# Last layer of a graph network: two tiles for loaded sums and two for output rows, and its loop written out

## The chip, the cores and the metric

The kernel runs on one core of one Trainium2 chip. The metric is the device time of one execution in microseconds (us). Three timed runs of the kernel before gave 6300.57, 6303.4 and 6309.35 us, so the median is 6303.4 us.

## The reference

Four graph layers are applied to 6250 nodes with 128 features; 106,250 edges carry messages. After each layer the input is added and every row is normalised. What matters here is the fourth layer:

```
msgs = edge_val[:, None] * x[edge_dst]
h1 = segment_sum(msgs, edge_src, num_segments=n)
degree = segment_sum(edge_val, edge_src, num_segments=n)
h1 = h1 / (degree[:, None] + 1e-06)
h = concatenate([x, h1], axis=1)
x = _layernorm(x + h @ W)
```

Here `_layernorm` subtracts a row's mean and divides by the root of its variance plus 1e-5. All of it is float32.

## The kernel before

The nodes are padded to 49 blocks of 128 rows; `X` holds all of them in the on-chip memory. Five engines run programs of their own and meet only at semaphores. Three sparse layers and an edge network with an MLP come first. They and the scatter of the last layer take up the kernel until some 6196 us. In that scatter GpSimd adds rows of weighted messages to three copies of the sums in device memory (`sums_d`, line 591); three copies, so that additions to one row do not follow each other too closely.

The change concerns what follows the scatter: the dense end of the last layer. It walks over the 49 blocks in 7 groups of 7 blocks (`GROUPS`, `GROUP`), so one group is a tile of 128 partitions by 896 columns. A group g goes through these steps:

- SyncE, `load_sums(g)` (lines 508 to 513): waits until VectorE has reduced group g-1 (`sums_used`), then issues three transfers of 448 KB each, one per copy of the sums, into the tile `SG`. There is one `SG`.
- VectorE, `mean_rows(g)` (lines 1313 to 1324): adds the three copies (line 1316, a reduction over 2688 columns into `S1`), copies the group's rows of `X` to `T` (line 1321), and multiplies the sum by one over the degree into `TX` (line 1322). Before the two writes it waits until TensorE has turned group g-1.
- TensorE, `turn_last(g)` (lines 1672 to 1678): transposes the 14 blocks of `T` and `TX` into PSUM.
- ScalarE, `evacuate_last(g)` (lines 866 to 870): copies both results to `XT` and `HT`.
- TensorE (lines 1682 to 1688): 28 matrix products of 128x128 with the two halves of the weights, into PSUM banks 0 and 1. It waits for VectorE to have read the banks' last contents (`product_read`).
- VectorE, `result(g)` (lines 1326 to 1331): waits for the product and for `out_stored`, the landing of group g-1's output rows, and adds `X` to the product into tile `A` (line 1329); then `statistics` (lines 1125 to 1133) finds mean and variance of `A`.
- GpSimd (lines 603 to 605): reciprocal root of the variance (line 552), then minus mean times that (line 557).
- ScalarE, `finish(g)` (lines 872 to 876): normalises `A` in place, 7 instructions (line 765), and issues the 448 KB store of it to the output from its own DMA queue (line 875).

VectorE's order is fixed: mean_rows(0), then for each g from 0 to 5 mean_rows(g+1) and result(g), and at last result(6). ScalarE's is evacuate_last(0), then evacuate_last(g+1) and finish(g), and at last finish(6). TensorE's is turn, products, turn, products. All of these are hardware loops (`Fori`) whose waits compute their values from the loop's register.

`SG` lies in `space`, the memory in which gathered rows were kept before: 8192 columns, of which `SG` takes the first 2688. `rooms` holds five tiles of one group each: `A`, `T`, `TX`, the room of `XT`, and `B`, which only the MLP of the layer before uses.

Of the kernel before, what the change touches and what calls it, by code (L numbers as in the profile page):

```python
# [16 lines left out]
P = 128  # L17
# [4 lines left out]
GROUP = 7  # L22
GROUPS = BLOCKS // GROUP
SPAN = GROUP * P
# [14 lines left out]
TABLES = 3  # L39
# [8 lines left out]
def gnn_program(nc, x, edge_attr_t, first_dst, dst_t, src_t, weight_t, w0_t, w1, w2, e_w1, e_w2, e_w3,  # L48
                e_wd1, e_wd2, w_last, row_vectors, e_b1, e_b2, e_bd1, out):
    f32, bf16, i32, u32 = mybir.dt.float32, mybir.dt.bfloat16, mybir.dt.int32, mybir.dt.uint32  # L50
    ALU = mybir.AluOpType
    ACT = mybir.ActivationFunctionType
    AX = mybir.AxisListType
    ds = bass.ds

    with ExitStack() as ctx:
# [3 lines left out]
        def sem(name):  # L60
            return ctx.enter_context(nc.semaphore(name))
# [57 lines left out]
        def in_space(at, *shape):  # L119
            n = shape[0] * shape[1]  # L120
            return space[:, at:at + n].rearrange("p (a b) -> p a b", b=shape[1])
# [5 lines left out]
                       .rearrange("p (a b) -> p a b", b=P) for n in range(3)]  # L127
        PQ = in_space(0, GROUP, 2 * P)
        HD = in_space(0, 4, SPAN)
        SG = in_space(0, TABLES, SPAN)  # L130
        S1 = acc[:, 0:SPAN]
        IX = [sb(f"IX{b}", [P, HALF], i32) for b in range(2)]
        rows3 = [sb(f"rows3{b}", [3, HALF * P], bf16) for b in range(2)]
# [35 lines left out]
        A, T, TX, XT_room, B = (rooms[:, n * GROUP:(n + 1) * GROUP, :] for n in range(5))  # L169
# [95 lines left out]
        r_ready = sem("r_ready")  # L265
        scattered = [sem(f"scattered{j}") for j in range(TABLES)]
        r_free = sem("r_free")
        sums_in = sem("sums_in")
        sums_used = sem("sums_used")
        out_stored = sem("out_stored")  # L270

        block = ctx.enter_context(nc.Block())

# [58 lines left out]
        def x_group(g):  # L332
            return X[:, ds(g * GROUP, GROUP), :]
# [40 lines left out]
        def _(sp):  # L374
# [131 lines left out]
            for j in range(TABLES):  # L506
                sp.wait_ge(scattered[j], 16 * len(range(j, STEPS * BATCH, TABLES)))
            def load_sums(g):
                sp.wait_ge(sums_used, g)
                for t in range(TABLES):  # L510
                    rows = sums_d[t][0:NODES, :].rearrange("(b p) d -> p b d", p=P)
                    sp.dma_start(SG[:, t, :].rearrange("p (a b) -> p a b", b=P),
                                 rows[:, ds(g * GROUP, GROUP), :]).then_inc(sums_in, 16)

            load_sums(0)
            with sp.Fori(1, GROUPS) as g:
                load_sums(g)
            sp.wait_ge(out_stored, 16 * GROUPS)


        @block.gpsimd
        def _(pool):
            nc.gpsimd.iota(iotaI, pattern=[[1, P]], base=0, channel_multiplier=0).then_inc(made_iota, 1)
            nc.gpsimd.iota(iopI[:], pattern=[[0, 1]], base=0, channel_multiplier=1).then_inc(made_iota, 1)
            nc.gpsimd.memset(srcI[:, CHUNKS:CHUNKS_AHEAD], 0).then_inc(made_iota, 1)
            nc.gpsimd.memset(minus_half[:], -0.5).then_inc(made_iota, 1)
            pool.wait_ge(made_iota, 4)

            def gather_half(k, table, used, i, b):
                pool.wait_ge(idx_ready[k][b], i + 1)  # L530
                if used is not None:
                    pool.wait_ge(used[b], i)
                elif not (type(i) is int and i == 0):
                    pool.wait_ge(h1_product, i * 4 + (2 * b - 2))
                pool.sem_inc(gate["pool"], 1)
                for j in range(HALF):
                    pool.indirect_dma_start(  # L537
                        G[b][:, j, :], None, table,
                        bass.IndirectOffsetOnAxis(ap=IX[b][:, j:j + 1].bitcast(u32), axis=0),
                    ).then_inc(gathered[k][b], 16)  # L540

            def gathers(k, table, used):
                for b in range(2):
                    gather_half(k, table, used, 0, b)
                with pool.Fori(1, ITERATIONS) as i:
                    for b in range(2):
                        gather_half(k, table, used, i, b)

            def rsqrt(s, n, z):

                pool.wait_ge(var_ready[s], n + 1)
                nc.gpsimd.tensor_tensor(rstd[z][:], var[z][:], minus_half[:, 0:GROUP], ALU.pow).then_inc(root_ready[s], 1)

            def shifts(s, n, g, z):

                pool.wait_ge(root_ready[s], n + 1)
                nc.gpsimd.tensor_tensor(shift[:], minus_mean[:], rstd[z][:], ALU.mult).then_inc(shift_ready[s], 1)

            gathers(0, x, scaled)
            pool.wait_ge(t_stored[0], 16 * UNITS)  # L560
            gathers(1, table1, summed[1])
            pool.wait_ge(t_stored[1], 16 * UNITS)
            gathers(2, table2, summed[2])
            for b in range(2):
                pool.wait_ge(p_stored[b], stores(b, 2))
            gathers(3, table_p, None)
            rsqrt(3, 0, 0)

            def mlp_part(g):
                rsqrt(3, g + 1, 0)  # L570
                rsqrt(4, g * 2, 1)
                rsqrt(4, g * 2 + 1, 1)
                shifts(4, g * 2 + 1, g, 1)

            with pool.Fori(0, GROUPS - 1) as g:
                mlp_part(g)
            rsqrt(4, 2 * GROUPS - 2, 1)
            rsqrt(4, 2 * GROUPS - 1, 1)
            shifts(4, 2 * GROUPS - 1, GROUPS - 1, 1)


            pool.wait_ge(zeroed, 16 * TABLES * ZERO_PARTS)
            def scatter_batch(i, q):

                t = i * ROUND + q
                pool.wait_ge(r_ready, t + 1)
                for j in range(BATCH):
                    table, before = (q * BATCH + j) % TABLES, (q * BATCH + j) // TABLES
                    pool.wait_ge(scattered[table], i * (16 * ROUND * BATCH // TABLES) + 16 * before)
                    pool.sem_inc(gate["pool"], 1)  # L590
                    pool.indirect_dma_start(  # L591
                        sums_d[table],
                        bass.IndirectOffsetOnAxis(ap=RX[q % 2][:, j:j + 1].bitcast(u32), axis=0),
                        R[q % 2][:, j, :], None, compute_op=ALU.add,
                    ).then_inc(scattered[table], 16)
                pool.sem_inc(r_free, 1)

            with pool.Fori(0, ROUNDS) as i:
                for q in range(ROUND):
                    scatter_batch(i, q)  # L600
            for q in range(STEPS - ROUNDS * ROUND):
                scatter_batch(ROUNDS, q)
            with pool.Fori(0, GROUPS) as g:
                rsqrt(5, g, 0)
                shifts(5, g, g, 0)

# [2 lines left out]
        def _(act):  # L609
# [151 lines left out]
            def normalise(to, source, s, g, z):  # L761

                act.wait_ge(shift_ready[s], g + 1)
                for j in range(GROUP):
                    last = nc.scalar.activation(to[:, j, :], source[:, j, :], ACT.Identity,
                                                bias=shift[:, j:j + 1], scale=rstd[z][:, j:j + 1])
                return last
# [102 lines left out]
                nc.scalar.copy(HT[:], bank(4, 2)[:, 0:SPAN]).then_inc(acc_set[4], 1)  # L870

            def finish(g):
                normalise(A, A, 5, g, 0).then_inc(t_ready[4], 1)
                act.wait_ge(t_ready[4], g + 1)
                act.dma_start(out.rearrange("(b p) d -> p b d", p=P)[:, ds(g * GROUP, GROUP), :], A[:]
                              ).then_inc(out_stored, 16)

            evacuate_last(0)
            with act.Fori(0, GROUPS - 1) as g:
                evacuate_last(g + 1)  # L880
                finish(g)
            finish(GROUPS - 1)
# [3 lines left out]
        def _(dve):  # L886
# [425 lines left out]

            def mean_rows(g):

                dve.wait_ge(sums_in, g * (16 * TABLES) + 16 * TABLES)
                nc.vector.tensor_reduce(S1, SG.rearrange("p t n -> p n t"), axis=AX.X, op=ALU.add
                                        ).then_inc(sums_used, 1)
                dve.wait_ge(sums_used, g + 1)
                dve.wait_ge(turned[4], g)
                dve.sem_inc(gate["dve"], 1)  # L1320
                nc.vector.tensor_copy(T[:], x_group(g))
                nc.vector.tensor_tensor(TX[:], blocks_of(S1), along(per_degree[:, ds(g * GROUP, GROUP)]), ALU.mult
                                        ).then_inc(tx_ready, 1)
                dve.wait_ge(tx_ready, g + 1)

            def result(g):
                dve.wait_ge(product[4], g + 1)
                dve.wait_ge(out_stored, g * 16)
                nc.vector.tensor_tensor(A[:], D, x_group(g), ALU.add).then_inc(product_read[4], 1)
                dve.wait_ge(product_read[4], g + 1)  # L1330
                statistics(5, A[:], 0, True)

            mean_rows(0)
            with dve.Fori(0, GROUPS - 1) as g:
                step.enter(g, 2)
                mean_rows(g + 1)
                result(g)
                step.leave(GROUPS - 1)
            result(GROUPS - 1)


# [388 lines left out]
```

## Time and profile before

| | us |
|---|---|
| median of three timed runs | 6303.4 |
| the profiled execution's own time | 6316.93 |
| its span, first to last instruction | 6315.1 |
| first load of sums issued | 6195.94 |
| first line 1329 (result of group 0) begins | 6218.78 |
| last line 1329 (result of group 6) begins | 6303.68 |

The profile's times are places on the time line of one execution, in us from the first instruction. A row of the time line has start, duration, engine, line, operation, the names it writes and reads, and in brackets how long its engine had been idle and what ended the wait. The granted clock of TensorE is given as a share of full speed: 0.50 is 1.2 GHz and 1.00 is 2.4 GHz. The DMA share is the mean busy share of the core's 16 DMA engines; records that overlap can bring it above one.

### The profile page before, as it was taken

Reading aid. Unit: us, or ns where it says so; the run is one execution under the profiler, and the core shown is the slowest. Engines: PE = TensorE matmul, PEld = TensorE weight load, DVE = VectorE, ACT = ScalarE, POOL = GpSimd, SP = SyncE. Lnnn points to the kernel's source line nnn. Section 1 sums busy time; section 2 is a strip of 40 time slices with the busy share of each in tenths; the row PEclk is TensorE's granted clock in tenths of the full one; section 3 lists DMA queues with packets and bytes.
Section 4 is the critical chain, followed back from the end, with each engine's and each line's share of the span. In section 5 each row is a group of like instructions: output and inputs, shape, how many; then the busy total and the mean of one; then the engine's idle time right before and its main releaser. Section 6 shows DMA issues by size and latency. Waiting matters only on the chain.

```text
span 6315.1 us, 88013 instructions
## 1 busy us (share of the span) xinstructions
PE 4057.6 (64%) x21135; PEld 3392.0 (54%) x21135; DVE 2954.0 (47%) x6723; ACT 1029.1 (16%) x3122; POOL 4489.8 (71%) x4210
## 2 busy tenths in 40 slices
PE   3343345666666655555568888888866666666663
PEld 3333334566666533333357888887644445454443
DVE  5555555555555565555555555555631112112113
ACT  2222223000000100000021111111322222222222
POOL 7777775677777677777756777776158888888882
PEclk7665656655555655556579999999765555555556
DMA  4111111111111211111125555554035555555553
GB/s 156 52 52 52 52 52 55 51 51 51 51 52 52 65 53 52 53 52 52 53 85 150 150 150 152 150 154 125 12 58 72 70 72 72 69 72 73 69 69 90
DMA packets 553803, 484.83 MB, mean 77 GB/s; under 512 B 101081, under 2 KB 480345, under 8 KB 553762
## 3 DMA queue, kind: packets, MB, share of 16 engines
q0 software_dynamic: 226304, 272.90, 21.4%
q1 hardware_dynamic: 321074, 208.24, 11.2%
q10 hardware_dynamic: 6384, 3.21, 0.2%
q8 instruction: 18, 0.29, 0.0%
q14 instruction: 23, 0.19, 0.0%
HBM read 399.56 MB, written 84.39 MB: 77 GB/s over the span
## 4 chain that ended last, share of the span: by engine, by line
DMA 31%; POOL 24%; PE 24%; issue 15%; ACT 3%; DVE 2%; ACTq 1%; DVEq 0%; POOLq 0%; SPq 0%
POOL space L537 19%; DMA sums<-R,RX 16%; PE ps L1399 7%; DMA space<-table,IX 7%; POOL sums L591 4%; DMA space<-in_x,IX 4%; DMA space<-table_p,IX 3%; PE ps L1551 2%; PE ps L1552 2%; PE ps L1561 2%; PE ps L1570 2%; PE ps L1550 2%; ACT space L637 2%; PE ps L1620 1%; PE ps L1433 1%
## 5 line engine op out<-in xcount | busy, mean ns | idle before, releaser
L537 POOL DMA_INDIRECT space<-table,IX x1664 | 1582.7, 951 | 614.9 <-issue 535.0
L1399 PE MATMUL ps<-space 128*128 128x128 f32 x4992 | 1141.1, 421 | 1088.8 <-ACT space L637 574.7
L1399 PEld LDWEIGHTS ps<-space 128*128 128x128 f32 x4992 | 1068.3, 325 | 1158.5 <-issue 867.2
L591 POOL DMA_INDIRECT sums<-R,RX x832 | 1287.9, 1548 | 275.0 <-issue 225.9
L1002 DVE TENSOR_TENSOR acc<-acc,ps 128x128 f32 x2496 | 717.0, 287 | 934.5 <-PE ps L1399 676.9
L537 POOL DMA_INDIRECT space<-table_p,IX x832 | 785.1, 944 | 352.1 <-issue 262.7
L537 POOL DMA_INDIRECT space<-in_x,IX x832 | 789.1, 948 | 271.4 <-issue 265.1
L1650 PE MATMUL ps<-Mw,ET 128*128 128x128 f32 x1664 | 428.2, 438 | 490.9 <-ACT Mw L839 490.9
L1303 DVE TENSOR_TENSOR ET<-ps,srcF 128x512 f32<-128x512 f32 x208 | 143.9, 692 | 1178.4 <-PE ps L1650 1172.7
L1650 PEld LDWEIGHTS ps<-Mw,ET 128*128 128x128 f32 x1664 | 368.0, 326 | 550.7 <-ACT Mw L839 412.2
L615 ACT COPY IX<-srcI 128x8 int32 (+1 forms) x418 | 81.3, 195 | 2758.0 <-DMA space<-table,IX 2004.7
L1640 PEld LDWEIGHTS ps<-space,OT 128*128 128x128 f32 x1664 | 367.1, 325 | 175.8 <-issue 175.8
L1640 PE MATMUL ps<-space,OT 128*128 128x128 f32 x1664 | 427.6, 438 | 4.1 <-DMA space<-table_x 4.1
L953 DVE TENSOR_TENSOR space<-ps,dloc 128x1024 f32<-128x1024 f32 x312 | 380.3, 1220 | 26.6 <-DVE acc L1002 24.8
L1551 PE MATMUL ps<-space,EW 128*128 128x128 f32 x1664 | 335.8, 285 | 0.0
L1552 PE MATMUL ps<-OT,space 128*128 128x128 f32 x1664 | 335.7, 285 | 0.0
L1550 PE MATMUL ps<-ident,space 128*128 128x128 f32 x832 | 246.1, 296 | 129.4 <-DMA space<-table_p,IX 105.6
L1209 DVE TENSOR_TENSOR acc<-acc,ps 128x128 f32 x832 | 235.1, 283 | 200.4 <-DVE acc L1209 115.0
L986 DVE TENSOR_TENSOR H<-ps,srcF 128x512 f32<-128x512 f32 x208 | 143.9, 692 | 343.5 <-PE ps L1399 312.7
L786 ACT ACTIVATE H<-ps,eb 128x512 f32<-128x512 f32 x208 | 143.0, 688 | 941.9 <-PE ps L1552 898.3
L1378 PEld LDWEIGHTS ps<-ET,space 128*128 128x128 f32 x1568 | 291.5, 286 | 5.3 <-DVE ET L979 5.3
L1378 PE MATMUL ps<-ET,space 128*128 128x49 f32 x1568 | 289.1, 360 | 5.2 <-DVE ET L979 5.2
(199 smaller groups left out, 5490.6 us busy)
## 6 DMA issues: line engine op xcount, KB each, us to landing
space<-in_edge_attr_t SPq DMA_DIRECT2D x104, 512.0 KB
space<-table_q SPq DMA_DIRECT2D x832, 64.0 KB
space<-table_x SPq DMA_DIRECT2D x832, 64.0 KB
space<-table,IX POOLq DMA_INDIRECT x1664, 2.5
space<-in_x,IX POOLq DMA_INDIRECT x832, 2.5
space<-table_p,IX POOLq DMA_INDIRECT x832
sums<-R,RX POOLq DMA_INDIRECT x832, 3.3
sums<-zeros SPq DMA_DIRECT2D x30, 320.0 KB, 4.7
```

Of the source, the lines that this page charges most:

```text
L537: pool.indirect_dma_start(G[b][:, j, :], None, table, bass.IndirectOffsetOnAxis(ap=IX[b][:, j:j + 1].bitcast(u32), axis=0),).then_inc(gath ...
L591: pool.indirect_dma_start(sums_d[table], bass.IndirectOffsetOnAxis(ap=RX[q % 2][:, j:j + 1].bitcast(u32), axis=0), R[q % 2][:, j, :], None ...
L953: nc.vector.tensor_tensor(O[b], over(iota_ps, HALF), along(dloc[:, at]), ALU.is_equal).then_inc(onehot[k][b], 1)
L1002: step.go(nc.vector.tensor_tensor(acc[:, ds(starts[j], P)], acc[:, ds(starts[j], P)], bank(2 * b, 2)[:, j * P:(j + 1) * P], ALU.add))
L1209: step.go(nc.vector.tensor_tensor(acc[:, ds(n0, P)], acc[:, ds(n0, P)], bank(5 + s % 2)[:, j * P:(j + 1) * P], ALU.add))
L1378: mm(bank(6)[:, 0:BLOCKS], low_hot[b][:, j, :] if j < HALF else low_hot9, block_hot[b][:, j, :], start=False, stop=False)
L1399: last = mm(bank(2 * b, 2)[:, j * P:(j + 1) * P], rows[:, j, :], O[b][:, j, :], start=True, stop=True)
L1550: mm(to, G[b][:, q * BATCH + j, :], ident[:], start=True, stop=False, is_transpose=True)
L1551: mm(to, EW1[:, 0, :], Gw[b][:, q * BATCH + j, :], start=False, stop=False)
L1552: last = mm(to, Win[b][:, q * BATCH + j, :], OT[par][:, j, :], start=False, stop=True)
L1640: last = mm(bank(2 + par)[:, j * P:(j + 1) * P], OT[par][:, j, :], Win[b][:, q * BATCH + j, :], start=True, stop=True)
L1650: last = mm(bank(4 + par)[:, j * P:(j + 1) * P], ET[par][:, j, :], Mw[par][:, j, :], start=True, stop=True)
```

## The change

`SG` becomes two tiles in `space` that groups use in turn, each with its own semaphore, and the load of group g waits for the reduction of group g-2. The output rows of odd groups go to tile `B`, those of even groups to `A`, again with a semaphore each, and the result of group g waits for the store of group g-2. Two waits are added: before VectorE writes the statistics of group g, it waits for GpSimd's shift of group g-1; before GpSimd computes the root of group g, it waits until ScalarE has normalised group g-1. The loops of SyncE, GpSimd, ScalarE and VectorE over the groups are unrolled; TensorE's is not changed.

```diff
-        SG = in_space(0, TABLES, SPAN)
+        SG = [in_space(b * TABLES * SPAN, TABLES, SPAN) for b in range(2)]
...
             def load_sums(g):
-                sp.wait_ge(sums_used, g)
+                if g >= 2:
+                    sp.wait_ge(sums_used, g - 1)
                 for t in range(TABLES):
                     rows = sums_d[t][0:NODES, :].rearrange("(b p) d -> p b d", p=P)
-                    sp.dma_start(SG[:, t, :].rearrange("p (a b) -> p a b", b=P),
-                                 rows[:, ds(g * GROUP, GROUP), :]).then_inc(sums_in, 16)
-
-            load_sums(0)
-            with sp.Fori(1, GROUPS) as g:
+                    sp.dma_start(SG[g % 2][:, t, :].rearrange("p (a b) -> p a b", b=P),
+                                 rows[:, g * GROUP:(g + 1) * GROUP, :]).then_inc(sums_in[g % 2], 16)
+
+            for g in range(GROUPS):
                 load_sums(g)
-            sp.wait_ge(out_stored, 16 * GROUPS)
+            for b in range(2):
+                sp.wait_ge(out_stored[b], 16 * len(range(b, GROUPS, 2)))
...
-            with pool.Fori(0, GROUPS) as g:
+            for g in range(GROUPS):
+                if g >= 1:
+                    pool.wait_ge(t_ready[4], g)
                 rsqrt(5, g, 0)
                 shifts(5, g, g, 0)
...
             def finish(g):
-                normalise(A, A, 5, g, 0).then_inc(t_ready[4], 1)
+                rows = (A, B)[g % 2]
+                normalise(rows, rows, 5, g, 0).then_inc(t_ready[4], 1)
                 act.wait_ge(t_ready[4], g + 1)
-                act.dma_start(out.rearrange("(b p) d -> p b d", p=P)[:, ds(g * GROUP, GROUP), :], A[:]
-                              ).then_inc(out_stored, 16)
+                act.dma_start(out.rearrange("(b p) d -> p b d", p=P)[:, g * GROUP:(g + 1) * GROUP, :], rows[:]
+                              ).then_inc(out_stored[g % 2], 16)
...
-            with act.Fori(0, GROUPS - 1) as g:
+            for g in range(GROUPS - 1):
...
-                dve.wait_ge(sums_in, g * (16 * TABLES) + 16 * TABLES)
-                nc.vector.tensor_reduce(S1, SG.rearrange("p t n -> p n t"), axis=AX.X, op=ALU.add
+                dve.wait_ge(sums_in[g % 2], (g // 2 + 1) * (16 * TABLES))
+                nc.vector.tensor_reduce(S1, SG[g % 2].rearrange("p t n -> p n t"), axis=AX.X, op=ALU.add
...
             def result(g):
                 dve.wait_ge(product[4], g + 1)
-                dve.wait_ge(out_stored, g * 16)
-                nc.vector.tensor_tensor(A[:], D, x_group(g), ALU.add).then_inc(product_read[4], 1)
+                if g >= 2:
+                    dve.wait_ge(out_stored[g % 2], g // 2 * 16)
+                rows = (A, B)[g % 2]
+                nc.vector.tensor_tensor(rows[:], D, x_group(g), ALU.add).then_inc(product_read[4], 1)
                 dve.wait_ge(product_read[4], g + 1)
-                statistics(5, A[:], 0, True)
+                if g >= 1:
+                    dve.wait_ge(shift_ready[5], g)
+                statistics(5, rows[:], 0, True)
...
-            with dve.Fori(0, GROUPS - 1) as g:
-                step.enter(g, 2)
+            for g in range(GROUPS - 1):
                 mean_rows(g + 1)
                 result(g)
-                step.leave(GROUPS - 1)
```

## Rows read from the trace of the kernel before

**Rows 1.** Waits of the last stretch: engine, line, waited for: us, times, longest

```profile
DVE rooms L1329 <- DMA out_x<-rooms: 36.6, 6, 7.7
DVE acc L1316 <- DMA space<-sums: 49.4, 3, 44.0
PE ps L1685 <- DVE rooms L1329: 21.3, 4, 6.2
```

**Rows 2.** Chain that ended last, 6233.5 to 6250: start, us, what

```profile
6233.81 1.10 DVE rooms L1329
...
6239.27 2.82 ACT rooms L765 x7
...
6242.24 7.11 DMA out_x<-rooms
...
6249.49 1.10 DVE rooms L1329
```

**Rows 3.** Time line: VectorE in groups 0, 3 and 4, TensorE's last products of group 0

```profile
6202.86 3.23 DVE L1316 TENSOR_REDUCE acc<-space 128x896 f32<-128x2688 f32 x1 [43.96 <-DMA space<-sums]
...
6218.06 0.39 PE L1686 MATMUL ps<-WL,V 128*128 128x128 f32 x2
...
6218.78 1.09 DVE L1329 TENSOR_TENSOR rooms<-ps,X 128x896 f32<-128x896 f32 x1 [0.67 <-PE ps L1686]
...
6253.23 3.23 DVE L1316 TENSOR_REDUCE acc<-space 128x896 f32<-128x2688 f32 x1 [0.16 <-issue]
6256.75 0.63 DVE L1321 COPY rooms<-X 128x896 f32 x1 [0.28 <-DVE acc L1316]
6257.30 1.08 DVE L1322 TENSOR_TENSOR rooms<-acc,per_degree 128x896 f32<-128x896 f32 x1
```

**Rows 4.** Time line of ScalarE and its DMA queue, groups 4 to 6

```profile
6261.79 0.91 ACT L869 COPY rooms<-ps 128x896 f32<-128x896 f32 x1 [4.05 <-PE ps L1677]
...
6291.91 0.91 ACT L869 COPY rooms<-ps 128x896 f32<-128x896 f32 x1 [2.54 <-PE ps L1677]
...
6297.87 2.80 ACT L765 ACTIVATE rooms<-rooms,shift,rstd 128x128 f32<-128x128 f32 x7 [4.25 <-POOL shift L557]
6300.84 0.38 ACTq L875 DMA_DIRECT2D out_x<-rooms  x1
```

**Rows 5.** Time line, group 6: VectorE, and TensorE's first and last products

```profile
6288.91 1.09 DVE L1322 TENSOR_TENSOR rooms<-acc,per_degree 128x896 f32<-128x896 f32 x1
...
6293.68 0.49 PE L1685 MATMUL ps<-WL,rooms 128*128 128x128 f32 x2 [1.88 <-ACT V L870]
...
6296.68 0.39 PE L1686 MATMUL ps<-WL,V 128*128 128x128 f32 x2
...
6303.68 1.09 DVE L1329 TENSOR_TENSOR rooms<-ps,X 128x896 f32<-128x896 f32 x1 [7.67 <-DMA out_x<-rooms]
```

**Rows 6.** Stretches: busy us of PE, PEld, DVE, ACT, POOL; clock, DMA share, GB/s

```profile
6235.00:6241.20 6.20, 6.15 (x28) 6.05 (x28) 5.57 (x18) 1.93 (x5) 1.68 (x2) 0.50 0.00 0
6244.50:6250.50 6.00, 0.01 (x1) 0.00 (x0) 1.01 (x1) 1.71 (x2) 0.00 (x0) 0.79 0.77 215
6251.30:6254.70 3.40, 3.40 (x17) 3.40 (x17) 3.05 (x14) 0.00 (x0) 1.48 (x1) 0.50 0.00 0
6225.10:6227.70 2.60, 0.14 (x2) 0.00 (x0) 2.31 (x3) 1.98 (x6) 0.00 (x0) 0.97 0.08 23
6286.90:6290.00 3.10, 0.35 (x4) 0.16 (x2) 2.81 (x3) 2.47 (x7) 0.00 (x0) 1.00 0.00 0
6197.00:6203.00 6.00, 0.00 (x0) 0.00 (x0) 0.14 (x1) 0.00 (x0) 0.00 (x0) 0.50 0.87 229
6262.00:6264.00 2.00, 0.00 (x0) 0.00 (x0) 0.00 (x0) 1.51 (x2) 0.00 (x0) 1.00 1.14 341
```

**Rows 7.** Waits of VectorE over the whole kernel that no event explains

```profile
DVE acc L1002 <- issue: 8.7, 5, 5.4
DVE ET L1303 <- issue: 5.7, 1, 5.7
```

More of the change, by code:

```diff
@@ L267, in gnn_program @@
         r_free = sem("r_free")
-        sums_in = sem("sums_in")
+        sums_in = [sem(f"sums_in{b}") for b in range(2)]
         sums_used = sem("sums_used")
-        out_stored = sem("out_stored")
+        out_stored = [sem(f"out_stored{b}") for b in range(2)]
         block = ctx.enter_context(nc.Block())
```

## The prediction

> **What bounds the kernel now.** I read the views from the end backwards, because the diff touches only what follows the scatter. The waits of that stretch come first [rows 1]: VectorE waits 36.6 us, 6 times, at line 1329 for the output store (out_x), up to 7.7 us each; that is once for every group but group 0. TensorE's products then wait on line 1329, 21.3 us in 4 of the groups, so it is late because VectorE was. The chain of waits says the same [rows 2]: line 1329 at 6233.81, statistics, root on GpSimd, seven normalising instructions on ScalarE (2.82 us), the store (7.11 us), and line 1329 again at 6249.49. One lap takes 15.7 us, and nearly half is a store that nothing but the single tile `A` makes anyone wait for. The loads of sums held VectorE 49.4 us, but 44.0 of these are the wait for the scatter and the first load; two waits with 5.4 us are left [rows 1].
>
> The seven results run from 6218.78 [rows 3] to 6303.68 [rows 5]: 84.9 us in 6 laps, 14.15 each on average (without a load beside it the store is shorter, so the last two laps are). What lies behind the last start of line 1329 is 6315.10 - 6303.68 = 11.4 us, and the change leaves it as it is. So the whole gain or loss must come out of the 84.9 us and of what happens before 6218.78.
>
> **VectorE's own lap.** From line 1329 at 6249.49 [rows 2] to the next reduction at 6253.23 [rows 3] are 3.74 us: result and statistics. From that reduction to the end of line 1322 (6257.30 + 1.08 = 6258.38) are 5.15 us: mean_rows. With 0.07 us for the hand-over to line 1329, which I estimate from the like gap in the chain (line 1322 to its successor has no wait in it), VectorE alone needs 8.96 us per group.
>
> **TensorE's lap beside it.** With line 1322 done, TensorE turns 14 blocks, ScalarE copies twice, TensorE multiplies 28 times, then line 1329 may start. At full clock: line 1322 ends at 6290.00 [rows 5], the first copy starts at 6291.91 [rows 4], so 1.91; copy to first product 6293.68 - 6291.91 = 1.77; products to 6297.07, so 3.39 [rows 5]; from the last product's end, 6218.45, to line 1329, 6218.78, 0.33 [rows 3]. Sum 7.4 us. At the lower clock, 1.2 GHz, the first leg is 6261.79 - 6258.38 = 3.41 [rows 3, 4] and the products take 6.2 [rows 6], the row with 0.50 and x28; sum 11.7 us.
>
> **What the double buffer of rows gives.** Line 1329 of group g now waits for the store of g-2. A result starts the lap; its store is issued 8.43 us later (6242.24 - 6233.81), and takes 7.1 [rows 2], so tile A is free 15.5 us after the start, and it is wanted after two laps, 17.9 us. The store wait goes, with 2.4 us to spare. What is late next is VectorE itself: 8.96 us per lap against 7.4 of TensorE's chain at full clock. After result(0), five laps of 8.96 bring result(5), 44.8 us. Result(6) has no mean_rows ahead of it; it waits for the chain from line 1322, 7.4 - 0.07 = 7.3 us. Sum 52.1 instead of 84.9: 32.8 us less.
>
> **What the double buffer of sums gives.** Load g+2 is issued behind reduction g, as load g+1 was. From the first issue to the reduction it took 6202.86 - 6195.94 = 6.9 us; it now has two laps less one reduction, 14.7 us, to land. It would be needed: without it each lap would be reduction to reduction at least 3.23 + 6.9 or more, 10 us and up. At the head it gains nothing: the second reduction could start earlier, but line 1329 of group 0 waits for TensorE, whose last product ends at 6218.45 [rows 3], not for VectorE.
>
> It may cost something there. Loads 0 and 1 are now issued back to back, and reduction 0 is on the path (it leads to turn, copies, products, line 1329). If the second load's packets were served only behind the first's, the cost is 0; if they shared evenly, both would need about twice the bytes: 2.75 MB at the 341 GB/s of a busy stretch is 8.1 us, plus 0.9 to get going (6.9 less 1.38 MB at 229 GB/s), against 6.9: 2.1 us; at the first load's own 229 GB/s it is 12.0 + 0.9 - 6.9 = 6.0 [rows 6]. A gain is excluded, as no byte of load 0 comes earlier. I take 1 us. The Trainium skill ("DMA: Bandwidth & Descriptors", arbitration and HWDGE ordering) says that a DMA engine consumes one queue's descriptors in ring order and takes turns only between queues. By that the cost is 0, and 32.8 would stand one microsecond higher in my sum; no row here has two loads in flight on one queue.
>
> **Traffic.** One lap moves 4 x 448 KB = 1.84 MB; at 341 GB/s that is 5.4 us, at 229 it is 8.0 [rows 6]. Both lie under 8.96, so the DMAs don't take over, but a store that crosses a load may be longer than 7.1. Up to 9.5 is free.
>
> **The new waits.** The shift of group g-1 is ready some 2 us after VectorE wrote the variance, while VectorE is in mean_rows (5.15 us); statistics of g come later still. Behind this wait only VectorE's own statistics would queue. GpSimd's wait for the normalised rows of g-1: they are ready 6239.27 + 2.82 - 6233.81 = 8.3 us after line 1329 [rows 2], and the root of g is asked for at 8.96 + 3.6 = 12.6; for the last group, 7.3 + 3.6 = 10.9. Both cost nothing; if the cover were gone, ScalarE's finish and the store would slip by the same amount, and these have 2.4 us.
>
> **The unrolled loops.** Register arithmetic goes, but the gap in which it stood before the reduction is 0.16 us [rows 3]; at most 6 x 0.1 gained. Against it stands straight-line code that is executed once and must be fetched. The trace has waits of VectorE that nothing explains, the longest 5.7 and 5.4 us [rows 7], at the beginnings of new parts. Bounds: -0.6 (a gain) to two such stalls, 11 us; I take 1 us, because most new code in these rows ran with no wait of that kind. The Trainium skill ("Runtime: NRT & Kernel Launch", instruction fetch mechanics) has the sequencer prefetch sequential code and stall on taken branches instead; by it this term would be 0 or a small gain.
>
> **The clock.** It decides between 7.4 and 11.7. TensorE would be busy 1.6 + 3.4 = 5 of 8.96 us, with two gaps of about 2 us. The trace has it keep 1.00 over an idle 3.1 us at 6286.9 and nearly all of one at 6225.1 (0.97 over 2.6 us, then low), lose it within 6 idle us at 6244.5, and stay at 0.50 through 3.4 us of full work at 6251.3, rising only then [rows 6]. So most laps would be at the full clock, some partly not. VectorE's lap leaves 8.96 - 7.3 = 1.6 us: a slow turn (1.5 more) hides, slow products (2.8 more) show by 1.2. One or two such laps: I take 1.3 us.
>
> **Sum.** -32.8 + 1 + 1 + 1.3 = -29.5 us. The profiled execution's own time is 6316.93 for a span of 6315.1; it becomes 6287.4. It lies 13.5 us over the median of the three runs, 6303.4, and I put the gain on that: 6273.9 us, 0.47% less.
>
> **Rivals.**
>
> *A: the clock stays low (TensorE becomes the bound), 15%.* For it: it was at 0.50 at the beginning of most product runs. Then each lap is 3.41 + 1.77 + 6.2 = 11.4 us, six are 68.3, and 16.6 less 2 for head and code are gained: 6289. Against it: the denser work. The Trainium skill ("TensorE: Matmul & The Clock Gate", HAM oscillation) describes waits between bursts that send the clock down for every burst; the row with 6 idle us agrees, those with 2.6 and 3.1 hardly.
>
> *B: stores and loads get in each other's way, 7%.* If a store takes 12 us, tile A is free after 20.4 us and the lap is 10.2; 5 x 10.2 + 7.3 = 58.3, a gain of 26.6 less 3.3: 6280. For it: two loads may be in flight with a store. Against: the 7.1 us was measured beside a load.
>
> *C: slower, 3%.* VectorE's unrolled code stalls on its way in, once per group, where the loop's body had to come only once. At 5.7 us a stall [rows 7], seven cost 40 us, more than the gain of 32.8, and with the other terms the kernel lands near 6312; it decides from six stalls on. Two or three stalls (5%) give 6285 to 6290. Against it: the parts that are already straight-line show few such waits.
>
> *D: the change does something else, 2%.* Its description speaks of a bias moved to VectorE and of MLP tiles; the diff holds neither, so I give these nothing. If the gain were cut somewhere I have not looked, the time would stay near 6303.
>
> **Chances.** The forecast has 68%, A 15%, B 7%, few stalls 5%, C 3%, D 2%. A measurement of this kernel can tell about 0.2%, 12.6 us, from no change. Forecast, A and B are all beyond it; A by 2 us only, so a third of it counts as no change. Faster 0.89, same 0.08, slower 0.03. The range starts at 32.8 + 0.6 gained with 6 us for the scatter of the runs, 6264, and ends a little past A, 6290.
>
> **What would show it.** In the profile after, the span from the first to the last line 1329 is near 54 us, with laps of 9.0 and a last one of 7.4; line 1329 waits for TensorE or not at all, not for out_x; the reductions follow line 1133 with 0.2 us; VectorE is busy over 85% of the laps. A shows as laps of 11.4 with clock 0.50. B shows as waits for out_x or sums that remain. C shows as idle VectorE put down to issue. If the first result begins later than 6218.8 as seen from the first load (22.8 us), loads 0 and 1 shared. I am wrong if the laps stay over 12 us.

## The result, and the profile after

The changed kernel takes 6267.4 us in the median of five runs (6262.59 to 6277.04) against 6304.4 for five runs of the kernel before (6300.57 to 6311.98): a ratio of 0.994, 95% interval 0.9925 to 0.9955, 37 us less. The forecast was 6273.9 us, 29.5 less, in a range of 6264 to 6290.

The two profiled executions differ by more: the span falls from 6315.1 to 6260.3 us, 54.8 us. Only part of it is the change's. The tail, from the first load of sums to the end, was 119.2 us before (6315.1 - 6195.94) and is 82.2 after (6260.3 - 6178.11): 37.0 us. The rest, 17.8 us, is no more than the difference in one stage, the one with the MLP, whose code is the same in both: 18.2 us. The stage is taken from the first copy of line 759 (762 after) to the first scatter of the last layer. These are its rows, first before, then after (columns: busy us and number of PE, PEld, DVE, ACT and POOL; granted clock; DMA share; GB/s):

```profile
4414.20:4652.90 238.70, 190.77 (x844) 134.08 (x845) 140.26 (x518) 77.36 (x138) 32.50 (x28) 0.76 0.06 19
```

```profile
4414.40:4634.90 220.50, 166.15 (x835) 110.82 (x836) 140.41 (x518) 76.97 (x136) 32.54 (x29) 0.87 0.07 21
```

VectorE has the same work (518 instructions, 140 us), TensorE does the same matmuls (844 and 835 of them recorded) in 25 us less, at clock 0.87 instead of 0.76. The runs below show that this comes and goes with the execution, for kernels with one and the same code too. The tail alone is compared from here on.

The waits of the tail after, answering to [rows 1] (engine, line, waited for: us, times, longest):

```profile
DVE acc L1320 <- DMA space<-sums: 44.4, 1, 44.4
PE ps L1691 <- ACT V L873: 12.6, 7, 1.8
DVE rooms L1335 <- PE ps L1692: 7.0, 2, 3.5
```

Line 1335 is what line 1329 was. It no longer waits for out_x at all, where it did for 36.6 us, and the reductions wait for a load once, at the start. What is left are two waits for TensorE, in the first and the last group. VectorE's time line, groups 3 and 4, then 6:

```profile
6224.74 1.09 DVE L1335 TENSOR_TENSOR rooms<-ps,X 128x896 f32<-128x896 f32 x1
...
6228.22 3.23 DVE L1320 TENSOR_REDUCE acc<-space 128x896 f32<-128x2688 f32 x1
6231.63 0.63 DVE L1325 COPY rooms<-X 128x896 f32<-128x896 f32 x1 [0.17 <-DVE acc L1320]
6232.17 1.08 DVE L1326 TENSOR_TENSOR rooms<-acc,per_degree 128x896 f32<-128x896 f32 x1
6233.29 1.09 DVE L1335 TENSOR_TENSOR rooms<-ps,X 128x896 f32<-128x896 f32 x1
...
6248.83 1.09 DVE L1335 TENSOR_TENSOR rooms<-ps,X 128x896 f32<-128x896 f32 x1 [3.43 <-PE ps L1692]
```

From one line 1335 to the next are 8.55 us, and the only idle gap that its rows name in them is 0.17 us: VectorE is the bound. The same as stretches of about one lap, of groups 1, 2 and 4:

```profile
6207.42:6216.20 8.78, 6.41 (x42) 5.82 (x42) 8.25 (x21) 4.52 (x9) 1.68 (x2) 0.81 0.75 210
6216.20:6225.00 8.80, 5.38 (x44) 4.96 (x45) 8.38 (x21) 4.52 (x9) 1.68 (x2) 1.00 0.77 219
6233.70:6242.40 8.70, 5.29 (x46) 4.86 (x45) 8.28 (x21) 4.52 (x9) 1.68 (x2) 1.00 0.17 53
```

VectorE is busy 8.3 of 8.7 us, and the clock is at its upper level in all laps but one.

### The profile page after: what moved, and what is told of

Its sections match the earlier page's. It is cut to its first block, busy times and chain, and to the rows that moved or that the text cites. A ratio compares the mean times of both kernels' runs of the same rounds, so it can differ in the third digit from the quotient of the medians.

```text
span 6260.3 us, 87865 instructions
## 1 busy us (share of the span) xinstructions
PE 3932.3 (63%) x21133; PEld 3273.0 (52%) x21135; DVE 2954.3 (47%) x6723; ACT 1027.8 (16%) x3122; POOL 4488.7 (72%) x4210
## 4 chain that ended last, share of the span: by engine, by line
DMA 31%; POOL 24%; PE 22%; issue 16%; DVE 3%; ACT 2%; ACTq 1%; DVEq 0%; another core or an unknown queue 0%; POOLq 0%; SPq 0%
POOL space L538 19%; DMA sums<-R,RX 17%; PE ps L1405 7%; DMA space<-table,IX 7%; POOL sums L592 4%; DMA space<-in_x,IX 4%; DMA space<-table_p,IX 3%; PE ps L1557 3%; PE ps L1558 2%; PE ps L1567 2%; PE ps L1576 2%; PE ps L1556 2%; ACT space L640 2%; PE ps L1439 1%; PE ps L1544 1%
## 5 line engine op out<-in xcount | busy, mean ns | idle before, releaser
L1204 DVE TENSOR_TENSOR H<-ps,minus_b 128x512 f32<-128x512 f32 x208 | 143.9, 692 | 300.2 <-PE ps L1567 292.7
L1392 PE MATMUL ps<-rows,pick_src 3*128 3x512 bf16 x208 | 110.0, 529 | 271.8 <-DVEq L1010 263.5
```

## The experiments

For every kernel the tail is read from one profiled execution; the ratio of the timed runs to the kernel before on the same chip is given with its 95% interval, except for the two kernels that ran only once (the second load late, and the two additions alone). One tail by itself says little about a few us: the changed kernel's own was 82.2 us in one execution and 89.2 in another, as shown further down. "Lap" is from one result addition (line 1329 or its successor) to the next.

**The loops alone**

```diff
-            with dve.Fori(0, GROUPS - 1) as g:
-                step.enter(g, 2)
+            for g in range(GROUPS - 1):
```

(and in the same way those of SyncE, ScalarE and GpSimd, in the kernel before)

> The kernel before with its four group loops written out and nothing else changed. The changed kernel's VectorE lap was 8.55 us where I had worked out 8.96 from the loop's rows. Theory 1: the 0.41 us is the loops' register arithmetic; here it sits in the lap that the store closes, so line 1329 to line 1329 falls from 15.7 to about 15.3 us and the whole tail (first load of sums to the end, 119.2 us) by 2 to 4 us: about 6301. Rival: the 0.41 us came with the double buffers and not with the loops; then the tail stays at 119 us, 6304. Second rival, from my prediction: straight-line code must be fetched and stalls VectorE; then waits put down to issue of some 5 us appear and the tail is longer.

The tail is 115.8 us, 3.4 less. The ratio is 0.9992 (0.9981 to 1.0004), which by itself can't be told from 1. These are VectorE's rows: its second reduction and first result, then one lap:

```profile
6208.28 3.23 DVE L1316 TENSOR_REDUCE acc<-space 128x896 f32<-128x2688 f32 x1 [4.99 <-DMA space<-sums]
...
6213.35 1.09 DVE L1329 TENSOR_TENSOR rooms<-ps,X 128x896 f32<-128x896 f32 x1
...
6243.06 1.09 DVE L1329 TENSOR_TENSOR rooms<-ps,X 128x896 f32<-128x896 f32 x1 [6.80 <-DMA out_x<-rooms]
...
6246.54 3.23 DVE L1316 TENSOR_REDUCE acc<-space 128x896 f32<-128x2688 f32 x1
6249.94 0.63 DVE L1321 COPY rooms<-X 128x896 f32<-128x896 f32 x1 [0.17 <-DVE acc L1316]
...
6258.14 1.09 DVE L1329 TENSOR_TENSOR rooms<-ps,X 128x896 f32<-128x896 f32 x1 [6.57 <-DMA out_x<-rooms]
```

From line 1329 to the reduction are 3.48 us, where [rows 2, 3] had 3.74, and the gap ahead of line 1321 is 0.17 instead of 0.28: the same as in the changed kernel. So the shorter lap of VectorE comes from writing out the loops, not from the buffers. It is not what shortens this tail, though, for here the store still closes the laps. Of the 3.4 us, 0.8 lie ahead of the first result (22.06 us after the first load instead of 22.84), 0.7 between the results and the issue of their stores (mostly 8.3 us instead of 8.4), and 1.9 between that issue and the next line 1329, where the store lands; why it landed sooner no run shows. No wait of the kind that code fetching would leave appeared in the tail.

**Two tiles for rows, one for sums**

```diff
-        SG = [in_space(b * TABLES * SPAN, TABLES, SPAN) for b in range(2)]
+        SG = [in_space(0, TABLES, SPAN) for b in range(2)]
...
-                if g >= 2:
-                    sp.wait_ge(sums_used, g - 1)
+                if g >= 1:
+                    sp.wait_ge(sums_used, g)
```

> The changed kernel with one tile of sums for all groups (load g+1 waits for reduction g, as before), two tiles for rows, loops written out. Theory 1: without the second tile of sums the lap is reduction (3.23) plus load; with 6.9 us for a load alone and more beside a store it is 10.2 to 11.5 us against 8.55, so the tail is 82.2 + 6 x 2 to 3 = 93 to 99 us and the time 6279 to 6285. Rival: loads that follow each other are quicker than the first one (5 to 5.5 us), the second tile of sums was not needed, and the tail is within 2 us of 82.2.

The tail is 94.3 us; 0.9955 (0.9941 to 0.997). All six reductions after the first wait for the load; two of them:

```profile
6227.90 3.23 DVE L1320 TENSOR_REDUCE acc<-space 128x896 f32<-128x2688 f32 x1 [3.13 <-DMA space<-sums]
...
6238.30 3.23 DVE L1320 TENSOR_REDUCE acc<-space 128x896 f32<-128x2688 f32 x1 [1.75 <-DMA space<-sums]
```

Reduction to reduction is 9.8 to 12.0 us. With the store's wait gone the load takes its place. Once the rows have two tiles, the second tile of sums is worth 12.1 us against the changed kernel's tail of 82.2, and 5.1 against its other one, 89.2.

**Two tiles for sums, one for rows**

```diff
-                if g >= 2:
-                    dve.wait_ge(out_stored[g % 2], g // 2 * 16)
-                rows = (A, B)[g % 2]
+                if g >= 1:
+                    dve.wait_ge(out_stored[(g - 1) % 2], ((g - 1) // 2 + 1) * 16)
+                rows = A
```

> The changed kernel with one tile for rows, whose store every next result waits for, two tiles for sums, loops written out. Theory 1: the store closes the lap, as before: 8.2 us from line 1329 to the issue of the store plus 7.1 beside a load or 2.7 alone; tail 112 to 117 us against 119.2, 6297 to 6302. Rival: with the sums loaded ahead the store no longer shares the DMAs with a load and takes 2.7 us each time, laps of 11 us; tail near 98 us, 6284.

The tail is 113.9 us; 0.9986 (0.9975 to 0.9996). Laps beside a load are 15.2 to 15.7 us (15.0 to 16.0 before), and the three without one are 11.2; before there were two such laps. The second tile of sums alone gives 1.9 us on top of the unrolled loops' 3.4: 2.6 from the first result to the last, less 0.7 ahead of the first, where TensorE's products ran at the lower clock. The rival was wrong for three of the laps: the load is still issued behind a reduction that comes just before the store, so they still meet. Loops 3.4, loops with sums 5.3, loops with rows 24.9, all together 37.0: the parts don't add, because the two waits lay over one another. Each of these is one execution's tail, so the single parts are known to a few us only.

**The second load late**

```diff
+                if g == 1:
+                    sp.wait_ge(sums_in[0], 16 * TABLES)
```

> The changed kernel, but SyncE issues the second load of sums only when the first has landed. From the first issue to the first reduction the changed kernel took 7.11 us, the one before 6.92. Theory 1: loads on one queue are served in turn, so here it is also 6.9 to 7.1 us and the tail stays at 82 us (the second load, landing near 14 us after the first issue, is wanted at about 12, which costs VectorE nothing because TensorE holds result 0). Rival: the loads shared; then the first reduction comes clearly sooner, by 1 us or more.

The first reduction comes 6.93 us after the first issue, against 7.11 in the changed kernel: two loads in flight cost the first 0.2 us, not the 1 us that I took. But the tail is 89.0 us, 6.8 more. Only 1.3 of it lie ahead of the first result (22.1 us instead of 20.8), where TensorE's products ran at the lower clock for longer. From the first result to the last are 55.4 us instead of 50.0, in laps that the edit doesn't touch.

```profile
6225.53:6234.07 8.54, 4.83 (x42) 4.39 (x39) 8.12 (x20) 4.52 (x9) 1.68 (x2) 1.00 0.69 194
6234.07:6245.11 11.04, 9.21 (x45) 8.82 (x46) 8.13 (x21) 4.52 (x9) 1.68 (x2) 0.54 0.70 202
6245.11:6253.65 8.54, 4.82 (x42) 4.39 (x39) 8.12 (x20) 4.51 (x9) 1.68 (x2) 1.00 0.00 0
```

At clock 1.00 the lap is VectorE's, 8.54 us. At 0.54 TensorE needs 9.2 us for 42 transposes and products and the lap is 11.04.

**A busier TensorE**

```diff
                 turn_last(g)
+                for _ in range(8):
+                    mm(bank(6)[:, 0:P], ident[:], ident[:], start=True, stop=True)
...
                 last.then_inc(product[4], 1)
+                for _ in range(8):
+                    mm(bank(6)[:, 0:P], ident[:], ident[:], start=True, stop=True)
```

> The changed kernel with 16 products more per group on TensorE, 8 behind the transposes and 8 behind the 28 products, written to a PSUM bank that nobody reads: they fill the two gaps of some 2 us. In the changed kernel's profile all laps of results but one had clock 0.8 to 1.00 and took 8.55 us (tail 82.2); in the kernel with the late second load, same code in the laps, laps with clock 0.54 and 0.64 took 11.0 and 9.4 us (tail 89.0). Theory 1: those are the clock's, and a busier TensorE keeps 1.00: all laps 8.55 us, tail 81 to 83, and timed runs that scatter less. Rival: the clock falls whatever TensorE does, and then the filler makes slow laps longer (12 us or more); tail 85 to 95.

Between the first result and the last every lap is at clock 1.00, the five with a reduction in them 8.54, 8.78, 8.55, 8.54 and 8.55 us. TensorE is busy all the time:

```profile
6217.10:6225.60 8.50, 8.48 (x77) 8.29 (x76) 8.11 (x20) 4.51 (x9) 1.71 (x2) 1.00 0.06 15
6260.00:6268.10 8.10, 8.08 (x72) 7.89 (x72) 3.40 (x19) 4.24 (x9) 1.68 (x2) 1.00 0.19 57
```

The price is in the last lap, 8.0 us instead of 7.0, because there TensorE is the bound and works through the filler, and ahead of the first result (21.5 us instead of 20.8), where the first filler ran at the lower clock and held up the products. The tail is 84.0 us, 1.8 over the changed kernel's best. Its timed runs scatter as widely as the others' (6267.77 to 6284.57), though I had expected less; the MLP's stage, 235.2 us in this profile, has no filler, which may be why. The ratio is 0.9942 (0.9923 to 0.9962).

**Two additions for the reduction**

```diff
-                nc.vector.tensor_reduce(S1, SG[g % 2].rearrange("p t n -> p n t"), axis=AX.X, op=ALU.add
-                                        ).then_inc(sums_used, 1)
+                step(nc.vector.tensor_tensor(S1, SG[g % 2][:, 0, :], SG[g % 2][:, 1, :], ALU.add))
+                nc.vector.tensor_tensor(S1, S1, SG[g % 2][:, 2, :], ALU.add).then_inc(sums_used, 1)
```

> The changed kernel with the reduction over three copies (3.23 us) replaced by two additions of 896 columns (line 1329, an addition of the same size, takes 1.09). Theory 1: VectorE's own work bounds the laps at full clock, so they fall by 1.0 us to 7.5 and the tail by 5 to 6 us where the clock is high; where it is low TensorE bounds and nothing is gained. Rival: another engine or the DMAs bound at 8.55 already; laps stay at 8.5.

Laps of 7.53 us at clock 1.00, so VectorE was the bound at 8.55; but two laps at clock 0.81 take 9.2. From the first result to the last are 48.1 us instead of 50.0; the first result came 22.6 us after the first load instead of 20.8, and so the tail is 82.1 us, nothing gained:

```profile
6226.40:6234.30 7.90, 5.16 (x43) 4.73 (x43) 7.22 (x22) 4.55 (x10) 2.75 (x2) 1.00 0.88 233
6234.30:6243.50 9.20, 6.84 (x45) 6.60 (x46) 7.04 (x21) 6.19 (x14) 2.75 (x2) 0.81 0.92 252
```

**And without the copy of X**

```diff
-                nc.vector.tensor_copy(T[:], x_group(g))
...
-                    nc.tensor.transpose(bank(2, 2)[:, j * P:(j + 1) * P], T[:, j, :], ident[:])
+                    nc.tensor.transpose(bank(2, 2)[:, j * P:(j + 1) * P], X[:, g * GROUP + j, :], ident[:])
...
-            with pe.Fori(0, GROUPS) as g:
+            for g in range(GROUPS):
```

> The two additions as in the run beside it, and besides TensorE turns the blocks of X themselves, so that VectorE's copy of them into a tile goes (0.54 us from its start to the next instruction's) and TensorE's loop is written out too. Theory 1: VectorE's lap is 8.55 - 1.0 - 0.54 = 7.0 us, level with TensorE's chain of 7.0 to 7.4; tail at full clock 73 to 75 us, and 6258 to 6262 against 6267 if the runs before are at 6304. Rival: with laps of 7 us the loads and stores, 1.84 MB a lap and 5.4 us at 341 GB/s, or the store of g-2 (8.2 + 7.1 = 15.3 us against two laps, 14.0) become the bound; then line 1335 waits for out_x and laps are 7.7 or more.

The best laps are 6.99 us, as worked out, but each is followed by one of 10.0 to 10.2; the tail is 82.0 us, and 0.9942 (0.9927 to 0.9957). The rival named the wrong queue: no wait for out_x or for a load appears in these laps. ScalarE's order comes first:

```profile
6227.29 2.81 ACT L768 ACTIVATE rooms<-rooms,shift,rstd 128x128 f32<-128x128 f32 x7 [3.88 <-POOL shift L558]
...
6230.65 0.91 ACT L872 COPY rooms<-ps 128x896 f32<-128x896 f32 x1 [0.55 <-ACT rooms L768]
...
6232.42 0.79 PE L1690 MATMUL ps<-WL,rooms 128*128 128x128 f32 x2 [3.42 <-ACT V L873]
...
6237.45 1.09 DVE L1334 TENSOR_TENSOR rooms<-ps,X 128x896 f32<-128x896 f32 x1 [3.04 <-PE ps L1691]
```

The copies of the next group queue behind the normalising instructions, TensorE stands idle 3.4 us, its first pair of products then takes 0.79 us instead of 0.49, at the lower clock, and line 1334 waits for the products. How much of the lap is the order and how much the clock, the next kernel shows.

**Both, with the first of the two fillers**

The diff of the kernel above, and

```diff
                 turn_last(g)
+                for _ in range(8):
+                    mm(bank(6)[:, 0:P], ident[:], ident[:], start=True, stop=True)
                 pe.wait_ge(acc_set[4], g + 1)
```

> The kernel beside it (two additions, no copy) with 8 unread products behind the transposes of each group. Theory 1 (a busier TensorE keeps its clock): same best laps, 7.0 to 7.7, no slow ones, median of the timed runs 2 to 4 us below the kernel without the filler. Rival: no difference, or longer by up to 0.9 us per lap because TensorE is the bound now.

The tail is 78.2 us, laps 7.0 to 8.7 with clock 1.00 throughout; median 6267.44 where the kernel without filler had 6278.5 on the same chip, 0.9928 (0.9913 to 0.9943). The intervals of the two overlap, so the timed runs alone don't settle the difference; the clock of the laps speaks for it. The copies still queue behind the normalising instructions (3.42 us from line 1334 to the first copy in both kernels), but the products behind them run at the upper clock, and the first slow lap is 8.68 us instead of 10.22. So of the 3.2 us by which that lap exceeded 6.99, 1.7 are ScalarE's order and 1.5 the clock.

**Three kernels side by side**

The first is the changed kernel with no edit, the second the one just above, the third has the two additions and the filler behind `turn_last`:

```diff
-                nc.vector.tensor_reduce(S1, SG[g % 2].rearrange("p t n -> p n t"), axis=AX.X, op=ALU.add
+                step(nc.vector.tensor_tensor(S1, SG[g % 2][:, 0, :], SG[g % 2][:, 1, :], ALU.add))
+                nc.vector.tensor_tensor(S1, S1, SG[g % 2][:, 2, :], ALU.add).then_inc(sums_used, 1)
...
                 turn_last(g)
+                for _ in range(8):
+                    mm(bank(6)[:, 0:P], ident[:], ident[:], start=True, stop=True)
```

> The changed kernel once more, on the chip of the two beside it. The stage with the MLP, which the change does not touch, took 238.7 us in the profile before and 220.5 in the one after, and 224.6 to 235.2 in others with the same code there. Theory 1: that is TensorE's clock, by chance of the execution, and has no part in the gain; here the stage is anywhere from 220 to 240 us, the tail 82 to 89. Rival: the change made that stage faster; then it is 220.5 again. Time: 37 us below the kernel before on the same chip, within 6.

The changed kernel once more: 0.9948 (0.9935 to 0.9962), median 6272.4 against 6301.6. That is 29 us less, not 37 within 6. The MLP's stage is 220.3 us, as in the profile after, which is what the rival asked for. The other profiles, with the same code in that stage, speak against it. In all thirteen it was 220.3 to 238.7 us: the kernel just above had 220.5 in its first profile and 235.1 in its second, without an edit between them; five others that keep both buffers had 224.6 to 235.2 in theirs; and the one with the loops alone, on the old buffers, had 227.8. The kernel before has the longest, 238.7, but only one profile, so what is usual for it isn't known. The tail here is 89.2 us; its laps are 8.53, 11.04, 8.55, 9.39, 8.54 and 10.98 us, of which the first two:

```profile
6198.80:6207.30 8.50, 4.77 (x41) 4.34 (x39) 8.08 (x21) 4.51 (x9) 1.72 (x2) 1.00 0.15 38
6207.30:6218.30 11.00, 9.18 (x45) 8.79 (x46) 8.23 (x20) 4.52 (x9) 1.68 (x2) 0.53 0.83 232
```

> Two additions, no copy of X, 8 unread products per group: the same kernel as in the last call, now beside the changed one. Its tail was 78.2 us there against 82.2 in the changed kernel's profile. Theory 1: 4 to 8 us less than the changed kernel in the median. Rival: no difference beyond the scatter, because the copies of ScalarE, which queue behind its normalising instructions, take back what VectorE gained.

Tail 78.8 us; median 6268.1, 0.9941 (0.9928 to 0.9953). That is 4.4 us under the changed kernel beside it, less than the intervals can tell apart. One lap waited 2.77 us for out_x: with laps near 7 the store of g-2 is no longer always free.

> Two additions and the 8 unread products, with VectorE's copy kept and TensorE's loop as it was. VectorE's lap is 7.53 us (measured with the additions alone, where laps of 7.5 alternated with 9.25 at clock 0.81). Theory 1: with the clock held the laps are 7.5 to 8.3 and the tail 77 to 80 us. Rival: the slow laps come from ScalarE's order and not from the clock; then laps of 9 stay and the tail is 82.

Tail 76.8 us, laps 7.5 to 7.9 all at clock 1.00; median 6261.4, 0.9934 (0.9922 to 0.9946), the lowest of the three side by side:

```profile
6210.60:6218.10 7.50, 6.58 (x57) 6.20 (x55) 7.06 (x21) 2.64 (x5) 2.81 (x2) 1.00 0.17 38
6226.00:6233.60 7.60, 6.99 (x59) 6.61 (x60) 7.06 (x21) 4.58 (x10) 2.75 (x2) 1.00 0.92 246
```

The only difference to the kernel with additions alone is the filler, and the laps of 9.2 are gone: those were the clock's, not ScalarE's. In both kernels the first product comes 4.13 us after line 1335; the 28 products then took 4.8 us without the filler and 3.4 with it. Since the clock differs between executions, one pair of profiles would not be enough; but in all four profiles with filler every lap is at 1.00, and in all five of kernels with both buffers and no filler at least one lap is not. Against the changed kernel on the same chip it is 11 us in the median, 12.4 in the profiled tails; the intervals of the two ratios overlap, so the timed runs only suggest a gain, while the tails (76.8 against 82.2 to 89.2 us) show it for this stretch.

## Why the prediction was right, step by step

- **The store goes, VectorE comes next.** Shown. No wait for out_x is left, and undoing either buffer brings back the wait that it removed (94.3 and 113.9 us of tail).
- **VectorE's lap, 8.96 us.** It is 8.54 to 8.77. The term that was too small is what writing out the loops saves, "at most 6 x 0.1 gained": the loops alone show 0.26 us less between line 1329 and the reduction and 0.11 less behind the reduction. I had looked only at the gap that the row of the reduction names (0.16), not at the longer way from result to reduction. Five laps took 43.0 us instead of 44.8.
- **The last lap, 7.3 us from line 1329 to line 1329.** 7.00.
- **The head: no gain, and 1 us lost to sharing.** The sharing costs 0.2. The first result came 20.8 us after the first load instead of 22.8, and this step of the prediction was wrong in its reason. TensorE's first products ran at the upper clock, which is the execution's luck: with both buffers too the late second load had 22.1, with part of these products at the lower clock. (The 21.5 of the kernel with two fillers are another matter: its filler ran at the lower clock ahead of the products.) But luck gives only a part. In the two kernels with one tile of sums and these products at the upper clock (loops alone, rows alone) the first result came after 22.1 and 21.9 us and waited for nothing but VectorE, whose second reduction had waited 5.0 and 4.9 us for its load. The second tile takes that wait away, and is worth 1.1 to 1.3 of the 2.1 us. I had said that line 1329 waits there for TensorE and not for VectorE; that holds only while the products are slow (with two tiles of sums and slow products, in the kernel with sums alone, the first result came after 22.7).
- **Fetching of straight-line code, 1 us.** Nothing of it was seen in any tail. Line 1335 or its like has four waits put down to issue (2.31 us in the repeat of the changed kernel, 2.52 with the late second load, 1.75 and 1.76 with the two additions), but ahead of each TensorE's last product had ended 0.1 us before, so what it waited for was the products.
- **The clock, 1.3 us.** In the profile after it cost nothing, in the repeat 7 us. The two repeats of the same laps (89.0 and 89.2 us) hold turn and products both at the lower clock; I had let one or the other be slow, never both, and 1.5 + 2.8 - 1.6 = 2.7 us per such lap is near the 2.5 measured (11.04 less 8.54). Rival A was half true in those executions: alternate laps, not all.
- **Sum.** 29.5 forecast; 37.0 in the profiled tail: the 29.5, 2.1 from the head, 1.8 from VectorE's laps, 0.3 from the last lap, and the 3.3 of allowances that were not used. With the lower clock in the laps the same kernel's tail is 30.0 us shorter than before. That this is so near the forecast is luck in part: 4.2 us gained in head and laps that I had not counted stand against 7 us lost to the clock where I had allowed 3.3 in all. The medians give 37 in the first comparison and 29 in the second; they hold the MLP's stage and its scatter too, so that they match the two tails is no proof of either.
- **The median of the runs and the profiled execution.** I noted the 13.5 us between them and put the gain on the median, which was right. The profiled execution had the longest MLP stage of all (238.7 us against 220.3 to 235.2 in the others); that this makes up the 13.5 us is likely but not shown, as the timed runs have no profile.

Rivals B and C found no support in the changed kernel: no lap waited for out_x or a load, and none was slower than before. D found none either.

## What to carry to other kernels

When a lap is closed by the landing of a store, give its tile a second copy, and at once look which wait lay under it: here the load's was 5 to 12 us deep, by the execution, and would have kept a sixth to a third of the gain. An engine with no idle time in its lap is the bound, and there even writing out the loop (0.4 us in a lap of 9) counts. But below it TensorE, with gaps of 2 us, ran at either clock, and VectorE's shorter lap showed in the tail only together with a few unread products in the gap (76.8 us against 82.1 without them). A stage that the change does not touch belongs in the comparison of two profiles: here it held 18 of the 55 us.

## What the runs showed of the hardware

The granted clock made the same laps 8.54 or 11.04 us long. With TensorE busy 4.8 to 5.1 of 8.5 us in the fast laps, the clock was at 1.00 in one execution of the changed kernel in all laps but one, and in its repeat fell to 0.54, 0.64 and 0.53 in every other lap; with the filler, busy 6.6 to 7.0 of 7.5 us, it stayed. "TensorE: Matmul & The Clock Gate" of the Trainium skill (HAM oscillation) has a burst of matmuls start at the lower clock after a long wait for data, in every round of a loop. These runs agree in part: with waits of some 2 us the clock fell in every other lap of one execution of the kernel, and over the same waits it kept 1.00 in five laps out of six of the other.

GpSimd's reciprocal root (line 553) takes 1.48 us beside VectorE's reduction, but 2.18 beside the addition of two tiles that replaced it, and the multiplication behind it, beside the copy of X, 0.57 instead of 0.20; in the kernel with two additions, groups 2 and 5:

```profile
6237.98 2.18 POOL L553 TENSOR_TENSOR rstd<-var,minus_half 128x7 f32<-128x7 f32 x1 [4.70 <-DVE var L1137]
6240.24 0.57 POOL L558 TENSOR_TENSOR shift<-minus_mean,rstd 128x7 f32<-128x7 f32 x1
...
6264.01 1.48 POOL L553 TENSOR_TENSOR rstd<-var,minus_half 128x7 f32<-128x7 f32 x1 [6.42 <-DVE var L1137]
6265.57 0.20 POOL L558 TENSOR_TENSOR shift<-minus_mean,rstd 128x7 f32<-128x7 f32 x1
```

The last two of these ran with nothing of VectorE's beside them. Without the copy of X the multiplication ran beside VectorE's multiplication into `TX` and took 1.0 us. By these rows the normalising instructions start up to 1.5 us later, which brings them nearer to the next copies; no run takes this delay out alone. The Trainium skill ("SBUF — State Buffer", who interferes with whom) says that a VectorE instruction with two inputs in SBUF contends with a GpSimd instruction that reads SBUF. The rows agree: beside the additions and the multiplication, which have two inputs there, the GpSimd operations take 0.7 to 0.8 us longer, less than a whole VectorE instruction of 1.09.
